# Local attention of a Perceiver block: the product with the values one unit later, projections in another order, the layer norm of batch 3 at another place

**Trace summary.** How to read it: one execution, slowest core, us unless ns; L and a number is a source line. 1 busy time by engine, 2 the same in 40 slices (tenths; PEclk the granted TensorE clock), 3 DMA queues, 4 the chain that set the end, 5 groups by cost and what they waited for, 6 DMA issues and landing times. The chain is left out here.

```text
span 649.0 us, 10819 instructions
## 1 busy us (share of the span) xinstructions
PE 602.5 (93%) x4008; PEld 516.3 (80%) x4008; DVE 458.7 (71%) x802; ACT 336.4 (52%) x601; POOL 261.6 (40%) x315
## 2 busy tenths in 40 slices
PE   8999899999989999998988885999999999999993
PEld 7889888898879988995756673788888888888882
DVE  4866588767866698768776868677677677686650
ACT  4457422762356423563566671664756646556540
POOL 3327720774056532694543442032332423424312
PEclk9999999999998999999999985999999999999997
DMA  8978887899868736872000244899999999999933
GB/s 291 301 276 250 223 309 206 221 260 314 278 193 226 230 100 182 238 202 59 2 2 2 92 169 167 335 315 357 321 363 336 330 348 335 353 332 327 357 122 81
DMA packets 66035, 152.62 MB, mean 235 GB/s; under 512 B 7504, under 2 KB 47952, under 8 KB 55088
## 3 DMA queue, kind: packets, MB, share of 16 engines
q1 hardware_dynamic: 61568, 145.91, 67.0%
q0 software_dynamic: 4416, 6.03, 5.0%
HBM read 121.52 MB, written 31.46 MB: 236 GB/s over the span
## 5 line engine op out<-in xcount | busy, mean ns | idle before, releaser
L620 ACT ACTIVATE wide_high<-region_a 128x1024 fp32r<-128x1024 f32 (+1 forms) x108 | 106.2, 994 | 101.7 <-PE psum L1571 93.9
L1053 DVE TENSOR_TENSOR wide_low<-region_a,wide_high 128x1024 fp32r<-128x1024 f32 x92 | 112.4, 1224 | 62.9 <-ACT wide_high L620 62.9
L558 POOL TENSOR_TENSOR wide_low<-region_a,wide_high 128x512 fp32r<-128x512 f32 x64 | 82.3, 1288 | 26.2 <-ACT wide_high L620 22.3
L1354 PE MATMUL psum<-turned_high,wide_low 128*128 128x256 f32 x256 | 80.0, 313 | 8.5 <-DVE turned_low L969 7.3
L1588 PE MATMUL psum<-region_a,region_w 128*128 128x256 f32 x368 | 83.4, 380 | 0.3 <-ACT region_w L620 0.3
L1571 PE MATMUL psum<-wide_high,turned_low 128*128 128x512 f32 x184 | 78.0, 424 | 1.5 <-issue 0.8
L1588 PEld LDWEIGHTS psum<-region_a,region_w 128*128 128x128 f32 x368 | 69.4, 190 | 11.4 <-issue 1.6
L949 DVE STREAM_TRANSPOSE region_w<-region_w 128x512 f32<-128x512 f32 x96 | 66.5, 700 | 14.6 <-DMA region_w<-L_ffn_wd_dram 7.1
L1354 PE MATMUL psum<-turned_high,wide_high 128*128 128x256 f32 x256 | 73.0, 285 | 0.0
L1354 PE MATMUL psum<-turned_low,wide_high 128*128 128x256 f32 x256 | 72.7, 284 | 0.0
L1571 PE MATMUL psum<-wide_high,turned_high 128*128 128x512 f32 x184 | 72.1, 392 | 0.0
(11 more groups left out here) (199 smaller groups left out, 1214.0 us busy)
## 6 DMA issues: line engine op xcount, KB each, us to landing
region_a<-turned_up SPq DMA_DIRECT2D x23, 2048.0 KB, 9.4
region_a<-turned_down SPq DMA_DIRECT2D x23, 1024.0 KB, 6.8
region_a<-ctx_dram SPq DMA_DIRECT2D x16, 1024.0 KB, 9.0
turned_up<-region_w SPq DMA_DIRECT2D x64, 256.0 KB, 4.1
region_w<-L_ffn_wg_dram SPq DMA_DIRECT2D x16, 512.0 KB, 6.1
region_w<-L_ffn_wu_dram SPq DMA_DIRECT2D x16, 512.0 KB, 6.0
region_w<-L_ffn_wd_dram SPq DMA_DIRECT2D x16, 512.0 KB, 5.9
turned_down<-region_w SPq DMA_DIRECT2D x32, 256.0 KB, 3.9
```

The source lines that it names most:

```text
L558: nc.gpsimd.tensor_tensor(val_lo[:, g % 4], ctx_sb[n][:, g * PAIR:(g + 1) * PAIR, :], val_hi[:, g % 4].bitcast(F32), ALU.subtract).then_in ...
L620: return nc.scalar.activation(dst, src, ACT.Copy)
L1053: nc.vector.tensor_tensor(w_lo[:, k % RING], group_of(k), w_hi[:, k % RING].bitcast(F32), ALU.subtract).then_inc(low_ready, 1)
L1354: last = nc.tensor.matmul(bank[6 + c][:, 0:NTOK], v[:, g % 4, k, c * P:(c + 1) * P], p[:, g % 2, k, :], start=g == 0 and k == 0 and m == 0 ...
```

**Old kernel.**

- time, median of 3 runs: 648.7 us (648.09 to 649.38)
- the profiled execution's own time: 650.79 us
- its span in the profile: 649.0 us
- granted TensorE clock, mean over the span: 0.979
- TensorE busy: 602.5 us, 93%
- VectorE busy: 458.7 us, 71%
- ScalarE busy: 336.4 us, 52%
- GpSimd busy: 261.6 us, 40%

**Reference program.**

```python
x = x + _L0_xattn_ref(_layernorm(x), ctx_1024, w1_w, w1_b, w2_w, w2_b)
x = x + _L0_attn_ref(_layernorm(x), q_w, q_b, k_w, k_b, v_w, v_b, o_w, o_b)
x = x + _L0_ffn_ref(_layernorm(x), gate_w, wg, wu, wd)

def _L0_attn_ref(x, ...):                 # W = 64, H = 16, dh = 16, nb = N // W
    Q = (x @ q_w.T + q_b).reshape(B, N, H, dh)
    K = (x @ k_w.T + k_b).reshape(B, N, H, dh)
    V = (x @ v_w.T + v_b).reshape(B, N, H, dh)
    ...                                   # Kw, Vw: the block before and the block itself, 2 * W keys
    scores = jnp.einsum('bnqhd,bnkhd->bnhqk', Qb, Kw) / math.sqrt(dh)
    scores = jnp.where(mask, scores, -jnp.inf)
    wts = jax.nn.softmax(scores, axis=-1)
    out = jnp.einsum('bnhqk,bnkhd->bnqhd', wts, Vw).reshape(B, N, D)
    return out @ o_w.T + o_b
```

**Patch.** The product with the values of unit n - 1 is issued where that of unit n stood, behind score(n + 3), on TensorE and, for its eviction, on ScalarE; the last one stands behind the loop. The projections are issued in another order, and the waits that count them go by a list of that order. The layer norm of batch 3 on GpSimd stands behind the multiplication of unit 1 instead of unit 3, the turn of its rows in unit 4 instead of unit 6.

```diff
-LAST_NORM, LAST_TURN = 3, 6
+LAST_NORM, LAST_TURN = 1, 4
...
-FILL_AT = {0: (1, 2), 1: (1, 3), 2: (2, 0), 3: (2, 1), 4: (2, 2), 5: (2, 3), 7: (3, 0), 8: (3, 1), 9: (3, 2), 10: (3, 3)}
+FILL_AT = {0: (2, 0), 1: (2, 1), 2: (1, 2), 3: (1, 3), 5: (3, 0), 6: (3, 1), 7: (2, 2), 8: (2, 3), 9: (3, 2), 10: (3, 3)}
+FILL_ORDER = [(0, 0), (0, 1), (0, 2), (0, 3), (1, 0), (1, 1)] + list(FILL_AT.values())
...
             def project_out(b, f):
 
-                act.wait_ge(proj_done, b * len(FILLS) + f + 1)
+                act.wait_ge(proj_done, FILL_ORDER.index((b, f)) + 1)
...
                 local_evict(n)
                 if n == len(WORK) - 2:
                     root3(0)
-                local_out(n)
+                if n > 0:
+                    local_out(n - 1)
...
+            local_out(len(WORK) - 1)
             root3(2)
...
                 if (b, f) != (1, 0):
-                    pe.wait_ge(proj_out, b * len(FILLS) + f)
+                    pe.wait_ge(proj_out, FILL_ORDER.index((b, f)))
                 project(b, f, bank[7])
...
                 if n + LOOK < len(WORK):
                     if WORK[n + LOOK][1] == 0:
-                        pe.wait_ge(proj_out, WORK[n + LOOK][0] * len(FILLS) + 2)
+                        pe.wait_ge(proj_out, FILL_ORDER.index((WORK[n + LOOK][0], 1)) + 1)
                     local_score(n + LOOK)
...
-                local_weigh(n)
+                if n > 0:
+                    local_weigh(n - 1)
                 if n == LAST_TURN:
-                    pe.wait_ge(proj_out, (BATCH - 1) * len(FILLS))
+                    pe.wait_ge(proj_out, FILL_ORDER.index((BATCH - 1, 0)))
                     rows_turn(BATCH - 1)
...
+
+            local_weigh(len(WORK) - 1)
```

**Predicted.** It took the local-attention loop of score, row maximum and subtraction, plus TensorE's work between scores, as the bound; -4.0 - 2.3 - 0.7 + 2.8 = -4.2 us gave 644.5 us, range 641.0 to 648.5 us.

**Outcome.** New time over old: 0.9961, so close to no change.

| | before | after |
|---|---|---|
| time, median of 20 runs of each | 649.23 us | 646.88 us |
| ratio of the times, 95% interval | | 0.9961 (0.9942 to 0.9979) |
| span of the profiled execution | 649.0 us | 647.6 us |
| row maximum of unit 3 to that of unit 15 | 60.65 us | 57.72 us |
| first to last weighted row block of the experts | 214.70 us | 216.64 us |

The change made the kernel faster by 0.39% by the ratio, and the two medians differ by 2.4 us. (The kernel before was timed again beside it, so its median differs a little from the one ahead of the prediction.)

What follows compares the result with a forecast made beforehand.

Steps and rivals of the forecast that it cites:

- The direction and the bound: Local attention: score, row maximum and subtraction loop with TensorE's other work sets the pace; 4.2 us faster, chance of faster 0.77.
- The late product: Local-attention loop: product issued one unit later finds turned weights evicted; 4.0 us saved of 5.6 us waited.
- The keys of batch 3 two units earlier: Score of batch 3's first unit no longer waits for keys projected just ahead of it; 2.3 us saved.
- The early norm: Batch 3's norm on GpSimd behind unit 1: stall of about 2.8 us at unit 2's turn, 0.7 us saved later.
- The way to the other side: GpSimd's multiplications become the pace; 2.3 and 0.7 us gained, norm costs 4.8 us: 650.5 us; chance of slower 0.11.
- The order in which the last two units' evictions and outputs run: End of local attention: late evictions and outputs change order; given nothing in the sum.

**Why the prediction came out as it did.**

The main cause of the measured gain is that in the loop of the local attention TensorE's product no longer waits for the weights, nor its score for the keys, that ScalarE evicts: 4.9 and 2.3 us of waits between the two landmarks of the stretch are gone. With the product issued one unit later and the projections in the new order, but the norm of batch 3 left behind unit 3, the kernel took 642.74 us, a ratio of 0.9904 (0.9869 to 0.9939), and the stretch from the row maximum of unit 3 to that of unit 15 fell from 60.65 to 54.45 us. The layer norm of batch 3 moved ahead on GpSimd, behind unit 1, takes 3.3 us of these 6.2 us back: with it the stretch is 57.72 us and the time 646.88 us.

- **The direction and the bound.** The prediction took the loop of score, row maximum and subtraction, with TensorE's other work between two scores, as the pace, and forecast 644.5 us. The measured 646.88 us is faster than before by 2.4 us where 4.2 were forecast. The stretch, which leaves the other stages out, is shorter by 2.9 us.
- **The late product, forecast at -4.0 us of the 5.6 us waited.** Alone it took 2.9 us off the stretch and 3.6 us off the median (645.52 us against 649.15 beside it). The product's waits were gone, but TensorE's waits for GpSimd rose from 1.3 to 4.8 us, since it now reached the turns before the multiplied weights were ready. About 1.5 us of that stretch (an estimate from the two timelines) is a fall of the clock behind the wait for the keys, which the profile before does not have. Without it the gain would be about 4.4 us, so the 4.0 us were not far off.
- **The keys of batch 3 two units earlier, forecast at -2.3 us.** The wait went, but alone the new order was worth nothing (649.40 us, ratio 1.0008, stretch 0.4 us shorter). The prediction booked the two waits for ScalarE as two terms that add, and this one depends on the other: ScalarE evicts the keys, 1.91 us, ahead of the weights in its own order, and a product that wants these weights at once waits instead of the score. With the order alone the product's waits grew from 4.9 to 7.3 us. On top of the late product the same order took the stretch from 57.78 to 54.45 us, 3.3 us: the wait of 2.3 us for the keys was gone, and the granted clock stayed at 1.00 throughout. In the times this second step is not shown: 645.52 and 642.74 us have ratios to before whose intervals overlap (0.9894 to 0.9948 and 0.9869 to 0.9939). Both parts together took 6.2 us off the stretch, against 4.0 + 2.3 = 6.3 us forecast; that the sum came so near is in part luck, as neither term was that size alone and longer waits for GpSimd (1.9 us instead of 0.7 between the two landmarks) lie in it. In the kernel with the new order alone, the weights' turns had ended at 312.39 us, ScalarE's eviction of the keys began at 312.63 and that of the weights only at 314.43, behind it. The Trainium skill, in "PSUM — Partial Sum Buffer", section "Engine vs sequencer instructions", says that the queues of ScalarE, VectorE and GpSimdE are strict FIFO. The trace agrees with that order.
- **The early norm, forecast at a stall of 2.8 us less 0.7 us saved: +2.1 us. This is the step that failed, by its size.** With the norm behind unit 1 the stretch was 3.3 us longer than with it behind unit 3 (57.72 against 54.45 us). The wait itself was 3.9 us, longer than forecast: the multiplied weights were there at 317.9 us instead of 317.2, and TensorE was ready for them at 314.0 instead of 314.4. And the prediction had no term for the clock: behind that wait the granted clock was 0.57 between 318 and 322 us, and turn, mask and score of the next unit took 1.92, 1.06 and 1.08 us instead of about 1.09, 0.60 and 0.71, so VectorE sat idle 5.6 us. With eight products of zeros put into the wait the clock stayed at 1.00, the idle time was 4.0 us and the stretch 56.09 us: 1.6 us, half of the norm's price, is the clock. The Trainium skill, in "TensorE: Matmul & The Clock Gate", section "Part 1: The HAM clock gate", says that the array's default state is the throttled one, 1.2 GHz, which activity releases. The trace agrees, with 0.57 behind the wait and 1.00 once TensorE had worked again.
- **The way to the other side**, GpSimd as the new pace, with only the keys' time and 0.7 us gained: it came in part. GpSimd took over a share of the product's waits, but not the pace: the late product alone kept 2.9 us of gain in the stretch.

The order in which the last two units' evictions and outputs run was given nothing. From the row maximum of unit 15 to the first step of the choice of experts it took 19.3 to 20.2 us in all seven profiles: 20.2 before, 19.3 after, and 20.1 with the norm behind unit 3, so no gain or loss can be put down to it.

**What to carry to other kernels.**

Two waits for the same engine, at two places of one loop, need not be two terms that add: here taking away the score's wait alone handed its time to the product, which waits for the same ScalarE (stretch 60.24 us instead of 60.65), and the gain showed only once the product wanted its weights later. Before moving a side task forward on an engine that feeds the loop, ask what it stands ahead of: here the norm was wanted some units later and pushed a multiplication that was wanted at once, and it cost half of what the other two parts had won. And a wait of TensorE can have a price behind it, in the clock, that no count of waits shows: 1.6 us behind one of 3.9 us here. Look at the granted clock of the window that follows.

**What the runs showed of the hardware.**

The clock's answer to a pause did not go by the length of the wait alone. In the kernel before, TensorE waited 2.3 us for the keys of batch 3, and the granted clock behind it stayed at 1.00 (the mask took 0.61 us). In the kernel in which only the product was issued later, the same wait of 2.3 us was followed by 0.54 and 0.61 in the next two windows of 2 us, and the mask took 0.96 us. The windows of that kernel:

```profile
348.00:350.00 2.00, 0.00 (x0) 0.00 (x0) 0.41 (x2) 2.00 (x6) 1.48 (x1) 1.00 0.00 0
350.00:352.00 2.00, 1.95 (x12) 0.92 (x12) 0.00 (x0) 0.96 (x2) 0.41 (x1) 0.54 0.00 0
352.00:354.00 2.00, 2.00 (x23) 1.43 (x20) 1.66 (x2) 0.37 (x1) 0.00 (x0) 0.61 0.04 8
```

That also made the late product alone look poorer than it is, by about 1.5 us of its stretch (an estimate from the two timelines): its longest gap between two row maxima, 3.8 us of idle time of VectorE, stands there, where the kernel before shows 2.9 us. What let the clock fall in one of the two and not in the other stays open.
